# Decoder layer on one core: last gate logits from raw rows, digits set earlier, selection in two halves

### Which function is being tuned?

```python
x = x + self_attention(layernorm(x))
x = x + cross_attention(layernorm(x), ctx)
xn = layernorm(x)
gate = softmax(xn @ w_gate + b_gate)                 # 8 experts
mask = one_hot(top_k(gate, 2)).sum(-2)               # two experts per token
masked = gate * mask
route = masked / (masked.sum(axis=0) + 1e-6) * 2     # over the batch
ids = top_k(route, 512 of 1024 tokens)               # per expert and batch
x = x + scatter_add(gelu(xn[ids] @ W1 + b1) @ W2 + b2)   # chosen tokens only
```

### Which lines change?

The ten digit constants are set by VectorE in the last cross-attention tiles instead of just ahead of the routing. The logits of the last four tiles come from the raw rows `xt`: each tile is turned by TensorE and copied by ScalarE (`raw`), and multiplied with gate weights from which the column means were taken (`gw_c`, from the job `centre`); VectorE then scales the result with the reciprocal deviation. The scaling that gives the normalised rows of the last group moves from VectorE to GpSimd, and its turning to behind the first three `w1` jobs (four before). The choice is made in two halves of 512 tokens, the order of masks and second-layer tiles is new, and the warming matmuls ahead of the masks, as well as two of three warming groups around the gates, are gone.

```diff
-        plan += [("norm3", 3), ("gates", 0), ("norm3T", 3), ("gl", 3)]
+            if t - OUT_LAG in (13, 14):
+                plan.append(("raw", t - OUT_LAG - 1))
+        plan += [("raw", 14), ("gl", 12), ("gl", 13), ("norm3", 3), ("raw", 15), ("gates", 0), ("gl", 14), ("gl", 15), ("gateT", 0)]
...
-        W1_EARLY, W1_NEXT = 4, 1
-        jobs += [("w1", k, "act") for k in w1_order[:W1_EARLY]]
+        W1_EARLY, W1_NEXT = 3, 1
+        jobs += [("w1", k, "act") for k in w1_order[:W1_EARLY]] + turns("norm3T", 3)
...
+        last_part = [("masks", 0), ("w2", 0), ("w2", 1), ("masks", 1), ("w2", 2), ("w2", 3), ("masks", 2)]
+        last_part += [("w2", t) for t in range(4, 8)] + [("masks", 3)] + [("w2", t) for t in range(8, NT)]
...
+            pool.wait_ge(last_stats, 1)
+            i_ = ln_order.index(("norm3", 3))
+            after(pool, "norm3T", (1, 1))
+            for i in range(4):
+                pool.tensor_scalar(xn[:, i_ % 2, i, :], xt[:, 12 + i, :], mv[:, i, 0:1], ln_s[:, 2, i:i + 1],
+                                   ALU.subtract, ALU.mult).then_inc(ln_done if i == 3 else ln_tile, 1)
             pool.wait_ge(thr_known, 1)
-            pool.tensor_scalar(equal, rr, r_s[:, 1:2], None, ALU.is_equal).then_inc(equal_done, 1)
+            for hf in range(2):
+                cols = slice(hf * 512, (hf + 1) * 512)
+                pool.tensor_scalar(equal[:, cols], rr[:, cols], r_s[:, 1:2], None, ALU.is_equal).then_inc(equal_done, 1)
...
+                elif kind == "raw":
+                    b_ = job(pe, "raw", k)
+                    taken(pe, index["xo", k])
+                    for c in range(CC):
+                        last = pe.transpose(b_[:, c * P:(c + 1) * P], xt[:, k, c * P:(c + 1) * P], ident[:, :])
+                    end(last)
+                elif kind == "gl":
+                    taken(pe, index["raw", k])
+                    if k == 12:
+                        taken(pe, index["centre", 0])
+                        b_gl = job(pe, "gl", 0)
+                    for c in range(CC):
+                        last = pe.matmul(b_gl[:, (k - 12) * E:(k - 11) * E], raw_T[:, k - 12, c, :], gw_c[:, c, :],
+                                         start=(c == 0), stop=(c == CC - 1), skip_group_check=True)
...
-            b_ = job(pe, "mask", (0, 0))
-            keep_warm(b_, WARM_MASK)
-            pe.wait_ge(chosen, 1)
...
-            step(dve.tensor_tensor_scan(prefix, equal, equal, 0.0, ALU.add, ALU.bypass))
-            step(dve.scalar_tensor_tensor(out=least, in0=prefix, scalar=count, in1=equal, op0=ALU.is_le, op1=ALU.mult))
-            dve.tensor_tensor(sel_b, above, least, ALU.add).then_inc(chosen, 1)
+            def select(hf):
+                cols = slice(hf * 512, (hf + 1) * 512)
+                dve.wait_ge(equal_done, hf + 1)
+                step(dve.tensor_tensor_scan(prefix[:, cols], equal[:, cols], equal[:, cols], 0.0, ALU.add, ALU.bypass))
+                step(dve.scalar_tensor_tensor(out=least[:, cols], in0=prefix[:, cols], scalar=count, in1=equal[:, cols],
+                                              op0=ALU.is_le, op1=ALU.mult))
+                dve.tensor_tensor(sel_b[:, cols], above[:, cols], least[:, cols], ALU.add).then_inc(chosen, 1)
+            select(0)
+            step(dve.tensor_tensor(count, count, prefix[:, 511:512], ALU.subtract))
+            for kind, k in last_part:
+                if kind == "masks":
...
+                    if k == 0:
+                        select(1)
+                else:
+                    finish_tile(k)
```

More of the change, by code:

```diff
@@ L58 @@
 AHEAD = 5
-WARM_BRANCH, WARM_MASK = 24, 16
+WARM_BRANCH = 24
 UNITS = 4
@@ L214, in decoder_layer @@
         gT, at = cut(ring_f, 0, [96, 512])
+        o_all_f = o_all[:, :, :].rearrange("p t c -> p (t c)")
+        raw_T, at = cut(o_all_f, 0, [P, 4, CC, P])
+        gw_c, at = cut(o_all_f, at, [P, CC, E])
         rrep, at = cut(ring_f, 0, [P, TPB, P])
@@ L262, in decoder_layer @@
         stored = [sem(f"stored{i}") for i in range(4)]
-        b2_ready = sem("b2_ready")
+        b2_ready, last_stats = sem("b2_ready"), sem("last_stats")
         ffn_const, gcentred, gexp_done = sem("ffn_const"), sem("gcentred"), sem("gexp_done")
@@ L290, in decoder_layer @@
         extras = {4: [("norm2", 2)], 6: [("norm2T", 2)], 7: [("norm2", 3)], 8: [("norm2T", 3), ("norm3", 0)],
-                  9: [("norm3T", 0)], 11: [("norm3", 1)], 13: [("norm3T", 1)], 15: [("norm3", 2)], 17: [("norm3T", 2)]}
+                  9: [("norm3T", 0)], 11: [("norm3", 1)], 13: [("norm3T", 1)], 15: [("norm3", 2)], 17: [("norm3T", 2)], 12: [("centre", 0)]}
         for t in range(NT + OUT_LAG):
@@ L305, in decoder_layer @@
             elif kind in ("oT", "norm2T", "norm3T"):
-                jobs += [(kind, (k, c), "dve" if (kind, k, c) == ("norm3T", 3, 1) else "act") for c in range(CC)]
+                jobs += [(kind, (k, c), "act") for c in range(CC)]
+            elif kind == "centre":
+                jobs += [("centre", 0, "dve")]
+            elif kind == "raw":
+                jobs += [("raw", k, "act")]
             elif kind == "gates":
-                jobs += [("gates", 0, "act"), ("gateT", 0, "dve")]
-            elif kind == "gl":
-                jobs += [("gl", k, "dve")]
+                jobs += [("gates", 0, "act")]
+            elif kind == "gateT":
+                jobs += [("gl", 0, "dve"), ("gateT", 0, "dve")]
             elif kind == "logits":
@@ L323, in decoder_layer @@
         jobs += [("w1", k, "act") for k in w1_order[W1_EARLY + W1_NEXT + 10:]]
[L324 to L328, removed]
+        last_part = [("masks", 0), ("w2", 0), ("w2", 1), ("masks", 1), ("w2", 2), ("w2", 3), ("masks", 2)]
+        last_part += [("w2", t) for t in range(4, 8)] + [("masks", 3)] + [("w2", t) for t in range(8, NT)]
+        for kind, k in last_part:
+            jobs += [("w2", k, "dve")] if kind == "w2" else [("mask", (m, k), "dve") for m in range(NM)]
         index = {(name, key): j for j, (name, key, _) in enumerate(jobs)}
@@ L678, in turned_group @@
                 for c in range(CC):
-                    if jobs[index[name, (g, c)]][2] == "act":
-                        copy(name, (g, c), lnT[:, c, g * 512:(g + 1) * 512])
+                    copy(name, (g, c), lnT[:, c, g * 512:(g + 1) * 512])
             b_ = result(act, "ctxT", 0)
@@ L789, in _ @@
                     turned_group(kind, k)
+                elif kind == "raw":
+                    act.activation(raw_T[:, k - 12, :, :].rearrange("p c q -> p (c q)"), result(act, "raw", k)[:, 0:2 * P],
+                                   ACT.Copy).then_inc(act_took, 1)
                 elif kind == "gates":
@@ L804, in _ @@
                 if i == W1_EARLY:
+                    turned_group("norm3T", 3)
                     act.wait_ge(routes_ready, 1)
@@ L1104, in _ @@
                     end(last)
+                elif kind == "centre":
+                    pe.wait_ge(gate_in, 16)
+                    b_ = job(pe, "centre", 0)
+                    for c in range(CC):
+                        last = pe.matmul(b_[:, 0:E], ones[:, :], gw_sb[:, c, 0:E], start=(c == 0), stop=(c == CC - 1))
+                    end(last)
+                elif kind == "raw":
+                    b_ = job(pe, "raw", k)
+                    taken(pe, index["xo", k])
+                    for c in range(CC):
+                        last = pe.transpose(b_[:, c * P:(c + 1) * P], xt[:, k, c * P:(c + 1) * P], ident[:, :])
+                    end(last)
+                elif kind == "gl":
[3 more added lines that the diff above has]
+                        b_gl = job(pe, "gl", 0)
+                    for c in range(CC):
+                        last = pe.matmul(b_gl[:, (k - 12) * E:(k - 11) * E], raw_T[:, k - 12, c, :], gw_c[:, c, :],
+                                         start=(c == 0), stop=(c == CC - 1), skip_group_check=True)
+                    if k == 15:
+                        end(last)
+                elif kind == "gateT":
                     b_ = job(pe, "gateT", 0)
@@ L1109, in _ @@
                         last = pe.transpose(b_[:, i * P:i * P + 96], gT[:, i * P:(i + 1) * P], ident[0:96, 0:96])
[L1110 to L1120, removed]
                     end(last)
@@ L1141, in _ @@
                 hidden(k)
+            turn_by_tile("norm3T", "norm3", 3)
             pe.wait_ge(rrep_done, 1)
@@ L1154, in _ @@
                 hidden(k)
-            b_ = job(pe, "mask", (0, 0))
-            keep_warm(b_, WARM_MASK)
-            pe.wait_ge(chosen, 1)
             pe.wait_ge(b2_ready, 1)
[L1159 to L1169, removed]
+            for kind, k in last_part:
+                if kind == "masks":
+                    pe.wait_ge(chosen, min(k, 1) + 1)
+                    for m in range(NM):
+                        end(pe.matmul(job(pe, "mask", (m, k)), pick[:, (k // 2) * NM + m, :],
```

(50 more changed lines are left out.)

### Where does the old version spend its time?

The page is one execution under the profiler, slowest core; times in us unless marked ns, Lnnn a source line. Parts: engine busy times, 40 slices in busy tenths (PEclk is TensorE's granted clock), DMA queues, the critical chain, the costliest instruction groups (busy, mean ns, idle before and its releaser), DMA issues.

```text
span 598.4 us, 15189 instructions
## 1 busy us (share of the span) xinstructions
PE 562.7 (94%) x5606; PEld 331.1 (55%) x5608; DVE 454.8 (76%) x838; ACT 355.9 (59%) x454; POOL 266.2 (44%) x194
## 2 busy tenths in 40 slices
PE   8899997999999999999999989899999999968798
PEld 7784364444444444444444458457756778523486
DVE  3745615999999999999999946897797765678752
ACT  2644656999999999999999942233133332232000
POOL 3074654666666666666666644244235321000100
PEclk9999999999999999999999989999999999999899
DMA  9703547344444444454444002000000000000012
GB/s 241 232 20 106 184 156 224 126 142 128 136 135 145 145 147 144 145 146 147 147 144 147 32 4 73 2 0 1 0 2 2 0 0 2 1 0 1 10 61 71
DMA packets 30094, 53.05 MB, mean 89 GB/s; under 512 B 5900, under 2 KB 19004, under 8 KB 30060
## 3 DMA queue, kind: packets, MB, share of 16 engines
q1 hardware_dynamic: 28752, 52.36, 28.0%
q10 hardware_dynamic: 1308, 0.25, 0.3%
HBM read 43.88 MB, written 8.72 MB: 88 GB/s over the span
## 4 chain that ended last, share of the span: by engine, by line
PE 32%; SPq 31%; issue 15%; DVE 10%; DMA 6%; POOL 3%; ACT 2%; POOLq 1%; DVEq 0%; ACTq 0%
SPq L441 27%; PE ps L1081 6%; PE ps L1093 6%; PE ps L941 5%; PE ps L1135 5%; DMA side<-d_bound 3%; PE ps L966 2%; DMA big<-in_L_xattn_w_v_dram 2%; PE ps L984 2%; SPq L451 2%; SPq L446 2%; PE ps L827 1%; DVE st L1179 1%; DVE xn_f L1203 1%; PE ps L923 1%
## 5 line engine op out<-in xcount | busy, mean ns | idle before, releaser
L1284 DVE TENSOR_TENSOR ring<-ps,side 128x1024 f32<-128x1024 f32 x192 | 226.4, 1217 | 29.1 <-PE ps L966 26.8
L768 ACT ACTIVATE ring<-ring 128x1024 f32<-128x1024 f32 x192 | 192.6, 1056 | 3.9 <-DVE ring L1284 2.7
L578 POOL TENSOR_TENSOR ring<-ring,xn_f 128x1024 f32<-128x1024 f32 x64 | 153.6, 2400 | 89.0 <-ACT ring L763 89.0
L966 PE MATMUL ps<-side 97*32 97x512 bf16 x2048 | 139.7, 380 | 9.2 <-DMA side<-d_bound 4.4
L984 PE MATMUL ps<-ring,v_st 128*32 128x256 f32 x2048 | 133.2, 379 | 0.4 <-ACT ring L768 0.3
L984 PEld LDWEIGHTS ps<-ring,v_st 128*32 128x32 f32 x2048 | 61.3, 109 | 51.8 <-ACT ring L768 1.6
L966 PEld LDWEIGHTS ps<-side 97*32 97x32 bf16 x2048 | 47.1, 95 | 74.9 <-DVE ring L1284 15.8
L763 ACT ACTIVATE ring<-ps 128x1024 f32<-128x1024 f32 x64 | 64.9, 1014 | 2.8 <-PE ps L966 2.8
L635 POOL TENSOR_TENSOR ring<-ring,x_s 128x1024 f32<-128x1024 f32 x16 | 30.5, 1903 | 78.1 <-DVE x_s L1351 78.1
L796 ACT ACTIVATE ring<-ring 128x1024 f32<-128x1024 f32 x16 | 16.9, 1058 | 76.9 <-DVE ring L1380 76.9
L1093 PE MATMUL ps<-xvw,ring 128*128 128x256 f32 x256 | 57.9, 380 | 0.6 <-ACT ring L675 0.6
(11 more groups left out here) (205 smaller groups left out, 652.3 us busy)
## 6 DMA issues: line engine op xcount, KB each, us to landing
side<-d_line SPq DMA_DIRECT2D x16, 832.0 KB, 11.2
xn_f<-d_eline SPq DMA_DIRECT2D x16, 576.0 KB, 12.1
d_k<-side SPq DMA_DIRECT2D x8, 384.0 KB, 2.5
d_q<-ring SPq DMA_DIRECT2D x8, 384.0 KB, 2.6
side<-d_q SPq DMA_DIRECT2D x32, 96.0 KB
side<-d_k SPq DMA_DIRECT2D x32, 96.0 KB
xt<-in_x_dram SPq DMA_DIRECT2D x4, 512.0 KB, 12.6
side<-d_q SPq DMA_DIRECT2D x32, 64.0 KB
```

The costliest lines, as they stand in the source:

```text
L578: pool.tensor_tensor(r_, r_, eslab[:, u // 2, jt * P:jt * P + S], ALU.mult).then_inc(factor_done, 1)
L768: act.activation(r_, r_, ACT.Exp).then_inc(exp_done, 1)
L966: last = pe.matmul(ps[32 * c:32 * c + 32, 2 * slot_of[gi] + q, :], st_k[0:STACK, u, jt * P + 32 * c:jt * P + 32 * c + 32], st_q[0:STACK, u ...
L1284: dve.tensor_tensor(ring[:, g % TPB, :], ps[:, 2 * slot_of[g]:2 * slot_of[g] + 2, :].rearrange("p a b -> p (a b)"), slab[:, u // 2, at:at ...
```

### How fast was the old version?

| | before |
|---|---|
| time, median of 3 runs | 604.66 us (602.88 to 605.23) |
| profiled execution, its own time | 600.12 us |
| span of that execution | 598.4 us |
| granted TensorE clock, mean | 0.994 of full speed |
| TensorE matmul busy | 562.7 us (94%) |
| VectorE busy | 454.8 us (76%) |
| ScalarE busy | 355.9 us (59%) |
| GpSimd busy | 266.2 us (44%) |

### What did the forecast say?

Two chains, on which TensorE and VectorE take turns, were taken to set the end. Gains of 3.2 us up to routing and net 2.4 us behind the threshold, together 5.6, lower 604.7 to 599.0 us, range 596.0 to 602.3.

### What happened to the run time?

The kernel now needs 1.1% less time.

| | before | after |
|---|---|---|
| time, median | 604.38 us of 4 runs (602.88 to 605.23) | 597.91 us of 4 runs (594.52 to 600.17) |
| ratio, 95% interval | 1 | 0.9894 (0.9862 to 0.9926) |
| profiled execution, own time | 600.12 us | 599.22 us |
| its span | 598.4 us | 597.5 us |

The change takes off 1.06%, 6.4 us (4.5 to 8.3). The two profiled executions differ by only 0.9 us. A row from well ahead of the change says why: VectorE's statistics for the first group of the third normalisation, in code that the change doesn't touch. It is a timeline row of VectorE, first of the kernel before, then of the kernel after.

What follows compares the result with a forecast made beforehand.

Steps and rivals of the forecast that it cites:

- First chain: From the last cross-attention matmul to the first routing operation: TensorE's own queue becomes the limit, routing starts 3.2 us earlier.
- the last tile: Last cross-attention tile on TensorE: eight new small fp32 instructions (centre, two raw turns) end it about 0.96 us later.
- the twelve small instructions: On TensorE after the last cross-attention tile, ahead of the gate matmuls: twelve small fp32 instructions, 1.44 us.
- the eight: On TensorE behind the gate matmuls, ahead of routing: eight small fp32 instructions, 0.96 us.
- the warming and the four turns: On TensorE, ahead of VectorE's addition and the routing: warming and four transposes, about 1.2 us together.
- Falls into idle time: Ahead of routing: GpSimd's normalisation and the moved digits fall into idle time; no cost counted.
- The ten digit rounds stay as they are: Between the two chains, from routing to the known threshold: the ten rounds stay unchanged; no gain or loss counted.
- Second chain: From the known threshold to the first second-layer matmul: masks start 3.1 us earlier, 0.7 given back, net 2.4 us.
- the first half of VectorE's choice: After the threshold: about 1.5 us of GpSimd, then half of VectorE's 4.3 us; ready near 557.3, 3.6 us earlier.
- the third first-layer job behind the digits: On TensorE ahead of the masks: one job more, three of 1.84 us from 552.80, holds masks until about 558.3.
- the added group of masks: Between the second-layer tiles on TensorE: an added group of masks gives back 0.7 us.
- The way to the other side: Wait for first four mask products drops TensorE's clock to 1.2 GHz: costs about 8 us, ends near 607; slower 0.05.

### Why was the prediction right, and where its steps missed?

The prediction was 599.0 us, 5.6 us less than before, with a range of 596.0 to 602.3; measured were 597.91 us and a gain of 6.4 us (4.5 to 8.3). The main cause is two gains that add. Earlier routing, from the early digits and the raw rows, gave 3.9 us in the profiles, and with it alone the kernel was 3.1 us faster than before (ratio 0.9949). The choice in halves gave 2.05 us from the threshold count to the last addition (42.20 to 40.15), and alone, with TensorE kept busy through its waits, it was 2.3 us faster (ratio 0.9962). Together that is 5.4 us, inside the interval of the whole. That the forecast came so close is in part luck. In the profiles the first gain was 0.7 us larger than forecast, the second 0.35 smaller, and 0.7 us were lost between them, which the prediction had put at nothing.

**First chain, up to the routing.** The prediction said that TensorE's own queue becomes the limit and that routing starts 3.2 us earlier. The mechanism was right: VectorE waited for TensorE ahead of both last logit steps, 0.96 and 0.58 us, and with the scaling put back on VectorE, 1.38 us more work there, routing started at the same point (114.26 against 114.25 us after the common point in each profile, the first statistics of the third normalisation). The size was 0.7 us short, as every term of the sum was a little too large. TensorE ended the last tile 0.79 us later, not 0.96; the twelve small instructions, the gate matmuls and the eight took 4.14 us, not 4.32; the warming and the four turns 0.98, not 1.2; and VectorE's last addition and the step to routing 0.49, not 0.6. Half of the gain is the digits: set at their old place, one by one as before, they put the start off by 2.09 us. The raw rows, with whatever else changed ahead of the routing, bring the other 1.8 us.

**"Falls into idle time."** The prediction said that the moved digits and the scaling on GpSimd would both fall into idle time. This was right for the digits: behind them VectorE still waited 4.54 us for the next tile. It was wrong for GpSimd's scaling, and this is the step that failed. While GpSimd scaled, two of VectorE's comparisons took 0.53 and 0.52 us; with the scaling on VectorE they took 0.29, and routing started no later. The move gained nothing and cost 0.47 us there. The Trainium skill, SBUF — State Buffer, section "Who interferes with whom", says that a VectorE instruction with two inputs from SBUF contends with a GpSimd instruction that reads SBUF. The trace agrees that they contend; the loss was 0.24 us for each comparison, under GpSimd instructions of 1.22 us, and other such operations in the same stretch kept their 0.29 us.

**"The ten digit rounds stay as they are."** The prediction counted nothing for the way from routing to the threshold. It took 34.20 us instead of 33.52: the 0.47 us above, and 0.26 us in which VectorE stood idle ahead of one count. Such an idle time, of 0.26 us three times and 0.51 us once, stands in all four profiles with the scaling on GpSimd and in none of the four others. So it goes with the same move, but how isn't explained.

**Second chain, from the threshold to the second layer.** The prediction had the first half of VectorE's choice ready 3.8 us after the threshold count began (before, the whole choice was ready after 7.4), and the masks at 4.75 us, held by the third first-layer job behind the digits. The masks did begin at 4.73 us. But the half was ready only at 4.62 us, with TensorE done at 4.65: a tie. The largest miss in that half is the scan: 1.63 us, not half of 2.29, while GpSimd compared the second half; the second scan, without GpSimd, took 1.21. No run took GpSimd's work away from the first scan alone, so that it is the cause is argued and not shown. It makes up 0.5 of the 0.87 us by which the half came late; for the rest, the scan began 0.1 to 0.2 us later than forecast, and the two steps behind it took 0.75 and 0.42 us, not 0.64 and 0.35. The third job, then, cost nothing: with one job fewer behind the digits the masks still waited for VectorE, until 4.7 us after the count in both profiles of such a kernel.

The net gain was 2.05 us, where 2.4 was forecast. The prediction took the masks to start 3.1 us earlier, and it was 2.7 us: it read their start before from a row at 561.39 that counts seven of the eight masks, and the weights of the first were loaded at 560.98. The first second-layer tile came 2.91 us earlier (7.78 us after the count began, against 10.69), and the added group of masks behind it took 0.86 us, not 0.7.

**The way to the other side.** The prediction named TensorE's clock, which might fall to 1.2 GHz in the wait for the first mask products, and priced it at 8 us, for a quarter of the second layer at half speed. The fall is real, and smaller in the traces. With the choice in halves alone, and the rest as before, the first second-layer tile took 3.41 us instead of 1.99, at a granted clock of 0.60 over 4 us, and the kernel was not faster than before (ratio 1.0022, 0.9998 to 1.0046). With 29 small matmuls in the two waits, that tile took 2.00 us and the gain of 2.3 us was there. In the three profiles with the fall, 1.4 to 1.7 us were lost before the clock came back. The profiled execution of the change was spared; the change with the digits set late and the change with the scaling put back on VectorE were not, and took 41.83 and 41.75 us for the last stretch instead of 40.15. How often the change's own runs lose this stays open: 15 small matmuls added ahead of its first second-layer tile gave 597.05 us, and the intervals overlap. Open as well is why the choice in halves alone lost more in its runs than its one profile shows: the ratios with and without the small matmuls differ by 0.6%, 3.6 us (1.7 to 5.5 by an estimate from their intervals), the profiles by 1.45 us. The granted clock over whole executions points the same way: it was 0.990 on average over the twelve runs without the small matmuls and 0.994 over the twelve with them, by an estimate 2 us of the 602. For the change it was 0.995 over four runs, and 0.995 over six with its 15 small matmuls.

The Trainium skill, TensorE: Matmul & The Clock Gate, section "What's actually happening", knows two states of this clock, 1.2 and 2.4 GHz, and says that the lower one is the default, from which activity releases it. The stretch at 0.60 and the return to 1.00 behind it agree.

### What carries over to other kernels?

Price a step that is halved between two engines with both at work: a scan of 512 was 1.21 us alone and 1.63 us beside GpSimd. Moving work to an idle engine helps only if the one it leaves sets the end; here VectorE was waiting for TensorE anyway, and 0.7 us of loss came with the move. Before a start is read off a row of matmuls, compare the count in the row with the count in the code. When a serial chain gets shorter and its warming matmuls go with it, look at the first matmuls behind each remaining wait, in more than one execution: a 2 us wait can give back a 2 us gain.

### What did the runs show of the hardware?

- A wait of 2.03 us ahead of the second layer left the clock at 2.4 GHz in one profile (first tile 1.99 us) and led to 1.2 GHz in three others (granted clock 0.57, 0.60 and 0.63 over 4 us). Ahead of the turned routes TensorE waited 1.95 to 4.02 us. There the turns and the first-layer job behind them took 2.8 us in the profiles of before and after, and 4.2 to 5.4 us in those of all six variants, with a granted clock of 0.50 over 3 us in the kernel with the early routing alone. Code that was not touched fell on either side.
- In the kernel before, the clock fell too, but under the masks: at a granted clock of 0.55 over 3.2 us seven mask matmuls took 2.92 us, while VectorE's products set the pace. With the early routing alone, and the choice as before, the same seven took 1.67 us, and the last stretch was only 0.24 us shorter (42.20 to 41.96).
